# Adding pairs of scaled states on GpSimd before TensorE sums them, and one ScalarE table for exponential and logarithm

**Profile.** How to read it: one execution, slowest core, us unless ns; L and a number is a source line. 1 busy time by engine, 2 the same in 40 slices (tenths; PEclk the granted TensorE clock), 3 DMA queues, 4 the chain that set the end, 5 groups by cost and what they waited for, 6 DMA issues and landing times. The chain is left out here.

```text
span 2117.5 us, 43927 instructions
## 1 busy us (share of the span) xinstructions
PE 1944.8 (92%) x13241; PEld 1533.2 (72%) x13241; DVE 1903.4 (90%) x3692; ACT 1688.2 (80%) x3586; POOL 1480.2 (70%) x1754
## 2 busy tenths in 40 slices
PE   4999999995799999999999999999999999999860
PEld 2666666663478878787878878787887878787760
DVE  3999999994799999999999999999999999999973
ACT  1565565653899999999999999999999999999740
POOL 2688888886368678696968768696877869685420
PEclk9999999997999999999999999999999999999995
DMA  5122222211000000000000000000000000000408
GB/s 157 46 69 64 70 67 66 70 54 60 1 11 11 11 11 16 7 17 16 11 11 11 11 11 16 17 11 11 11 11 11 16 7 21 1 11 2 169 25 303
DMA packets 71548, 80.84 MB, mean 38 GB/s; under 512 B 12243, under 2 KB 63635, under 8 KB 69268
## 3 DMA queue, kind: packets, MB, share of 16 engines
q1 hardware_dynamic: 66132, 69.65, 10.3%
q10 hardware_dynamic: 5184, 8.39, 1.1%
HBM read 44.46 MB, written 33.55 MB: 37 GB/s over the span
## 5 line engine op out<-in xcount | busy, mean ns | idle before, releaser
L693 ACT ACTIVATE decay<-dtT,decay_rate 128x256 f32<-128x256 f32 x2048 | 863.7, 495 | 0.4
L574 PE MATMUL bank<-ident,decay 128*128 128x128 f32 x4096 | 617.7, 273 | 45.6 <-DVE state L827 20.7
L584 PEld LDWEIGHTS bank<-ident,scaled 128*128 128x128 f32 x4096 | 490.1, 142 | 213.3 <-issue 180.0
L584 PE MATMUL bank<-ident,scaled 128*128 128x128 f32 x4096 | 618.0, 274 | 0.2 <-POOL scaled L493 0.2
L574 PEld LDWEIGHTS bank<-ident,decay 128*128 128x128 f32 x4096 | 476.5, 141 | 61.7 <-ACT decay L693 51.6
L493 POOL TENSOR_SCALAR scaled<-state,bc 128x512 f32<-128x512 f32 x384 | 264.6, 697 | 209.8 <-DVE state L827 178.7
L493 POOL TENSOR_SCALAR scaled<-fresh,bc 128x512 f32<-128x512 f32 x384 | 265.3, 697 | 180.9 <-DVE fresh L827 122.7
L817 DVE TENSOR_TENSOR bank<-bank,fresh 128x512 f32<-128x512 f32 x512 | 340.0, 691 | 46.2 <-PE bank L574 42.5
L817 DVE TENSOR_TENSOR bank<-bank,state 128x512 f32<-128x512 f32 x512 | 343.6, 692 | 33.7 <-PE bank L574 30.4
L827 DVE SCALAR_TENSOR_TENSOR fresh<-dtx,bc,bank 128x512 f32<-128x512 f32 x512 | 357.1, 738 | 0.0
L827 DVE SCALAR_TENSOR_TENSOR state<-dtx,bc,bank 128x512 f32<-128x512 f32 x512 | 357.1, 738 | 0.0
(11 more groups left out here) (158 smaller groups left out, 3178.3 us busy)
## 6 DMA issues: line engine op xcount, KB each, us to landing
xt<-in_x_dram SPq DMA_DIRECT2D x64, 128.0 KB, 2.3
resid<-x SPq DMA_DIRECT2D x64, 128.0 KB, 1.7
normed<-xh SPq DMA_DIRECT2D x64, 128.0 KB, 1.7
ssm_out<-yo SPq DMA_DIRECT2D x32, 256.0 KB, 2.1
fin_r<-resid SPq DMA_DIRECT2D x8, 1024.0 KB, 12.5
xg<-normed SPq DMA_DIRECT2D x60, 128.0 KB, 2.1
mask_bc<-in_mask_BxS_ik_dram SPq DMA_DIRECT2D x64, 64.0 KB, 2.9
fin_y<-ssm_out SPq DMA_DIRECT2D x32, 128.0 KB, 2.9
```

The source lines that it names most:

```text
L574: mm = pe.transpose(dec_bank[i % DECAY_BANKS][:, m * P:(m + 1) * P], decay[:, i // BLOCK % 2, n % GROUP, m, t % HALF * P:(t % HALF + 1) * ...
L584: mm = pe.matmul(y_bank[t % HALF][:, m * P:(m + 1) * P], scaled[:, i % RING, m * P:(m + 1) * P], ident[:, :], is_transpose=True, start=Fal ...
L693: act.activation(decay[:, block % 2, e // CB, m, :], dtT[c % 2][:, m, half * HTOK:(half + 1) * HTOK], ACT.Exp, scale=decay_rate[:, m, n:n ...
```

**Old kernel.**

- time, median of 3 runs: 2119.62 us (2118.67 to 2122.14)
- span of the profiled execution: 2117.5 us
- TensorE (PE) busy: 1944.8 us, 92%
- VectorE (DVE) busy: 1903.4 us, 90%
- ScalarE (ACT) busy: 1688.2 us, 80%
- GpSimd (POOL) busy: 1480.2 us, 70%
- sums of scaled states (L584), 4096 matmuls, busy: 618.0 us
- turned decays (L574), 4096 matmuls, busy: 617.7 us
- GpSimd's scalings (L493), 768, busy: 264.6 + 265.3 us
- ScalarE table loads, 1060 to 1510 us of the span: 9 + 5 + 5, 1283 ns each

**Task.**

```python
xz = h @ W_in                          # 256 -> 2 x 512
xm, z = jnp.split(xz, 2, axis=-1)
xm = silu(causal_conv4(xm) + conv_b)
dtr, Bm, Cm = jnp.split(xm @ W_xp, [DTR, DTR + DS], axis=-1)
dt = softplus(dtr @ W_dt + b_dt)       # log(1 + exp(.))
A = -jnp.exp(A_log)                    # DI x DS = 512 x 16
def step(hst, inp):
    dt_t, B_t, C_t, x_t = inp
    dA = jnp.exp(dt_t[:, :, None] * A)
    hst = hst * dA + (dt_t * x_t)[:, :, None] * B_t[:, None, :]
    y = jnp.einsum('bds,bs->bd', hst, C_t)     # sum over 16 states
    return (hst, y)
y = (ys + xm * D_param) * silu(z)
out = x + gate * (y @ W_out)
```

**Change tried.** In each chunk ten pairs of neighbouring items (6 and 7, 10 and 11, 12 and 13, 20 and 21, and so on) are added on GpSimd: in the slot behind the second item's scaling it adds the first scaled state to the second, in the second's buffer. TensorE leaves the first of a pair out and sums the second alone, which waits for the addition. The count of sums in a chunk falls from 64 to 54, and all that waited for one goes by the new count. On ScalarE, behind the two Silu of a chunk (slot 9), the table set that holds exponential and natural logarithm is loaded by name.

```diff
+PAIRED = (7, 11, 13, 21, 23, 25, 29, 31, 33, 35)
...
+        def sums_before(c, i):
+
+            return c * (ITEMS - len(PAIRED)) + i - sum(p <= i for p in PAIRED)
+
+        def summed_item(eng, c, i):
+
+            if i < 0:
+                c, i = c - 1, i + ITEMS
+            if c >= 0:
+                last = i + 1 if i + 1 in PAIRED else i
+                eng.wait_ge(s_summed, sums_before(c, last) + 1)
...
-            reached(eng, s_summed, c * ITEMS + i + 1 - RING)
+            summed_item(eng, c, i - RING)
...
+            def add_pair(c, i):
+
+                gp.wait_ge(s_scaled_p, c * scalings(False, ITEMS) + scalings(False, i) + 1)
+                gp.tensor_tensor(scaled[:, i % RING, :], scaled[:, i % RING, :], scaled[:, (i - 1) % RING, :], ALU.add)\
+                    .then_inc(s_paired, 1)
...
                 if scanned(c) and i not in ON_SCALAR:
                     scale_state(c, i)
+                if scanned(c) and i - 1 in PAIRED:
+                    add_pair(c, i - 1)
...
             def sum_state(c, i):
 
+                if i + 1 in PAIRED:
+                    return
                 n, t = item_of(i)
-                scaled_item(pe, c, i)
+                if i in PAIRED:
+                    pe.wait_ge(s_paired, c * len(PAIRED) + PAIRED.index(i) + 1)
+                else:
+                    scaled_item(pe, c, i)
...
                         silu(k)
+                        if silu is silu_z:
+                            act.preload_act_table_set("natural_log_exp_and_others")
...
                     silu_x(k)
+                    act.preload_act_table_set("natural_log_exp_and_others")
                     act.activation(decay_rate[:, :, :], decay_rate[:, :, :], ACT.Exp).then_inc(s_prep_a, 1)
...
-                ve.wait_ge(s_summed, c * ITEMS + index_of(DS - 1, t) + 1)
+                summed_item(ve, c, index_of(DS - 1, t))
```

More of the change, by code:

```diff
@@ L245, in build @@
         s_scaled_a = sem("state_scaled_scalar")
+        s_paired = sem("scaled_state_pairs_added_gpsimd")
         s_summed = sem("scaled_state_summed")
@@ L439, in prefetch_resid @@
                 sp.wait_ge(s_state, (CHUNKS - 1) * ITEMS)
-                sp.wait_ge(s_summed, (CHUNKS - 1) * ITEMS)
+                summed_item(sp, CHUNKS - 2, ITEMS - 1)
                 moved(sp, CHUNKS - 1, "x3")
```

**Predicted.** VectorE sets the scan's time, TensorE close behind; of 5.4 us idle VectorE a chunk about 3.7 go (93.2 to 89.5 us), over 15 of 16 chunks 55 us, so 2119.6 becomes about 2065 us, range 2047 to 2095.

**After the run.** The kernel now needs 2.7% less time.

The kernel after takes 2063.79 us (median of 4, 2062.29 to 2065.26) against 2119.32 us before: a ratio of 0.9727, 95% interval [0.9712, 0.9742], 55.5 us less. That lies next to the 2065 us predicted. The way there was not the one predicted, as the experiments show.

The account below looks back on a forecast made before the run.

Parts of the forecast that it names:

- 3.7 of 5.4 us: In each scan chunk, about 3.7 us of VectorE's 5.4 us idle time would go, making a chunk 89.5 us.
- small term of their own: Around the logarithm, two of a chunk's four table loads, 1.28 us each, go, with most of 1.25 us idle VectorE.
- the 1.25 us that VectorE idles in the stretch from 1083.30 us: Slice around the logarithm: VectorE busy 3.41 of 4.66 us; most of this idle time would go with two table loads.
- TensorE's 4.4 us: Ten sums of four matmuls, 0.44 us each, give TensorE 4.4 us a chunk back in slots where VectorE waits.
- 12.8 us more fit: GpSimd's ten additions of 1.28 us a chunk come on top of 71.5 us; the resulting 84.3 us still fits.
- the ring: Ring of eight buffers: GpSimd is late with some scaled states, which TensorE and this ring then wait for.
- The forecast way to the slow side, 2135 us: GpSimd, 90% loaded, falls behind; TensorE waits about 1 us a chunk longer than it saves: about 2135 us; slower: 0.08.

**Why the prediction came out right, and where its steps failed.**

**The total.** 2065 us were forecast and 2063.8 measured. The chunk was forecast to become 3.7 us shorter and became 3.82 us shorter (93.66 to 89.85 us). Of VectorE's 5.39 us of idle time in a chunk 3.09 us went, and 0.73 us came from VectorE's instructions overlapping more, which the forecast didn't have: it took the idle time for all there was to win. That 3.7 of 5.4 us would go was an estimate with no row behind it, so that the total came out this near is in part luck.

**The main cause, as measured.** The gain belongs to the two halves together. The pairs alone bring 16.7 us (2103.4 us), the table loaded by name alone nothing (2121.6 against 2120.0 us), both 55.5 us. With the table alone the chunk stays at 93.53 us: TensorE's 64 sums hold it, and ScalarE's 2.5 us become idle time. With the pairs alone TensorE has ten sums less, but stands 2.5 us in each chunk waiting for ScalarE's copy of a z block, which frees the bank that TensorE needs and stands behind the 4.5 us of load, logarithm and load; the chunk takes 91.91 us. With both the chunk takes 89.85 us. So ten sums less are worth 1.75 us a chunk with four table loads and 3.68 us with two, and two table loads less are worth 0.13 us with 64 sums and 2.06 us with 54. Only with both reliefs in place does VectorE's idle time fall to 2.3 us a chunk.

**The step that failed: ScalarE as a limit.** The prediction named VectorE as what sets the time, with TensorE close behind, and took the two table loads for a small term of their own, most of the 1.25 us that VectorE idles in the stretch from 1083.30 us. Taking them out alone moved the chunk by 0.13 us. In that stretch TensorE was busy throughout (4.66 of 4.66 us), on skip terms, a projection and a sum, while ScalarE happened to load tables; being at the same time was taken for a cause. What was overlooked stood in the chunk's busy times: ScalarE was busy for 88.25 of 93.20 us, more than VectorE's 87.80. An engine that full can become the next limit as soon as the chunk gets shorter, and here it did: without the table by name TensorE's relief brought 1.75 us and not 3.7.

**TensorE's 4.4 us.** The prediction has a group of four matmuls worth 0.44 us and the ten groups in the slots where VectorE waits. The place agrees with the trace before: of VectorE's 5.39 us of idle time 5.18 lie between 1138.57 and 1185.40 us, about slots 13 to 45 of the chunk, where TensorE is busy without a pause. No kernel had the pairs at other slots. The amount was a little high: with two table loads in both kernels, the ten groups brought 3.68 us.

**GpSimd.** The forecast that 12.8 us more fit was right, and the fear that TensorE or the ring would wait for late states didn't come true: without the additions, and ten states missing, the kernel takes 2064.1 us, the same as with them. The addition took 1282 ns as read. The forecast way to the slow side, 2135 us, was a real question, but its 1 us a chunk had no row behind it. GpSimd's additions don't slow VectorE either: with all sums left on TensorE and ten additions a chunk that nobody uses, of 1040 ns each, VectorE's multiplication stayed at 693 ns and the time within 1 us. The Trainium skill (GPSIMD Engine Reference, Specifications) says that the two engines contend where VectorE has two SBUF inputs or a two-port mode. VectorE's multiplication and the step that adds the input read one of their tiles from PSUM, and the trace shows no contention.

**The loads.** Two loads cost 2.06 us a chunk where they stood. Put back in slot 50 or slot 14 of the kernel after they cost 1.25 and 1.08 us. So somewhat over half is ScalarE's plain work in order, of which its waits take up the rest: with the loads in slot 50 its idle time fell from 4.08 to 2.69 us a chunk. The other part goes with the place around the logarithm, where the loads make one piece of 4.5 us ahead of what TensorE needs; that the one piece is the reason isn't shown. With the pairs alone and the logarithm one slot later, behind the copy that TensorE waited for, the chunk got no shorter (92.1 us): TensorE then waited 2.58 us for a decay. The Trainium skill (ScalarE: Activation LUTs, Table sets: the hidden batching unit) says that one set holds both exponential and logarithm. The trace agrees: with it named, two loads a chunk are left instead of four, both at the Silus.

**What stays open.** No kernel tests what the last 2.3 us of VectorE's idle time in a chunk hang on, only that it isn't GpSimd. The trace of the kernel after puts 1.7 us of it down to six waits for turned decays, none over 0.4 us, and 0.4 us to VectorE's own gating.

**What to carry to other kernels.**

Where several engines are each busy for most of a repeated stretch (here 94 to 98%), write down a limit for each, not only for the one that waits last; a relief is worth the distance to the next limit, and two reliefs that bring 17 us and nothing alone can bring 55 us together, as here. So don't drop a change because it measured nothing alone: ask which engine held the time then. And before a wait is put down to what an engine does at the same moment, look at what the engine that is waited for was doing; if it never paused, it was its own work.

**What the runs showed of the hardware.**

With the pairs alone TensorE's wait of 2.5 us sometimes costs more than itself. The windows of that kernel around the wait of one chunk (busy times; PEclk is the granted clock, 1.00 is 2.4 GHz, 0.50 is 1.2 GHz):

```profile
core 0: us, PE busy (x) PEld busy (x) DVE busy (x) ACT busy (x) POOL busy (x), PEclk, DMA share, GB/s
...
1170.00:1174.00 4.00, 4.00 (x32) 3.35 (x30) 3.62 (x7) 3.95 (x5) 3.04 (x4) 1.00 0.00 0
1174.00:1176.60 2.60, 0.12 (x2) 0.00 (x0) 2.60 (x5) 2.59 (x5) 2.02 (x3) 0.94 0.00 0
1176.60:1180.40 3.80, 3.76 (x21) 3.77 (x22) 1.62 (x3) 3.80 (x9) 3.80 (x5) 0.59 0.13 35
1180.40:1184.00 3.60, 3.60 (x30) 3.07 (x28) 3.01 (x5) 3.60 (x10) 2.04 (x3) 1.00 0.38 109
```

TensorE stood still in the second stretch, and in the third its clock was at the lower level for most of the time. VectorE was busy for 1.62 of 3.80 us. This happened in four of the 14 chunks. Three of them took 93.35 to 93.52 us instead of 91.91, some 4.5 us of the whole time. The fourth is the first of all: behind a wait of 2.92 us the clock was 0.50, and it took 91.92 us, where the first chunk took 89.0 us with the logarithm one slot later. In the other ten the same wait left the clock at 1.00, and so did all 15 waits of 2.58 to 2.79 us in the kernel with the logarithm one slot later. So the length of the wait alone doesn't decide it; what does isn't shown. The Trainium skill (TensorE: Matmul & The Clock Gate, HAM oscillation — how this bites in real kernels) tells of waits between matmuls after which TensorE goes on at half its clock. The trace agrees, for a part of the waits.

A table load is followed at once by the next activation: in the kernel before, from a load's start at 1176.00 us to the logarithm at 1177.30 us it is 1.30 us, for a load of 1.28 us.
